# Both layer norms of an attention and routed-FFN layer centred through the weights, their squares summed on ScalarE, with setup and the last batches' stages reordered

**Profile.** One profiled execution on the slowest core, in us unless ns is written; L12 is line 12 of the kernel. 1 busy time (PEld: TensorE's weight loads), 2 busy tenths in 40 slices (PEclk: granted clock), 3 DMA queues, 4 the chain that ended last, 5 costly groups with the idle time before them and its releaser, 6 DMA issues.

```text
span 932.6 us, 14890 instructions
## 1 busy us (share of the span) xinstructions
PE 802.3 (86%) x4363; PEld 579.2 (62%) x4363; DVE 822.0 (88%) x1191; ACT 619.0 (66%) x2700; POOL 694.1 (74%) x411
## 2 busy tenths in 40 slices
PE   6387877777999999989999899999999999888584
PEld 3175665556667666766667766776676666774443
DVE  4999999999999999999999999999999999982101
ACT  1457666656887688857885688748986689544131
POOL 4459878897878788977988798987798888812603
PEclk9999899998999999999999999999999999999888
DMA  2300000110010111110111111110111000010200
GB/s 60 113 12 24 24 24 23 35 40 30 24 35 29 53 35 40 33 44 24 46 34 40 32 35 40 35 53 23 35 35 58 29 29 24 20 40 34 69 1 22
DMA packets 30004, 33.50 MB, mean 36 GB/s; under 512 B 4526, under 2 KB 27164, under 8 KB 29924
## 3 DMA queue, kind: packets, MB, share of 16 engines
q1 hardware_dynamic: 24550, 23.25, 7.9%
q0 software_dynamic: 4608, 8.51, 2.6%
q10 hardware_dynamic: 766, 0.79, 0.3%
HBM read 15.64 MB, written 21.17 MB: 39 GB/s over the span
## 4 chain that ended last, share of the span: by engine, by line
DVE 55%; issue 28%; PE 9%; ACT 4%; POOL 2%; DVEq 1%; DMA 0%; POOLq 0%; SPq 0%; ACTq 0%
DVE logits L617 28%; DVE pv_prod L637 9%; DVE psD L628 3%; DVE beats L705 3%; DVE bn L645 2%; PE psF L371 2%; PE psF L362 2%; PE psO L312 2%; DVE psD L625 2%; DVE rank_junk L707 2%; ACT expo L451 1%; DVE plus_sb L659 1%; DVE qk_prod L681 1%; PE psW L303 1%; DVE mv L653 1%
## 5 line engine op out<-in xcount | busy, mean ns | idle before, releaser
L553 POOL TENSOR_TENSOR qk_prod<-q_sb,kv_sb 128x3584 f32<-128x3584 f32 (+2 forms) x64 | 496.5, 7757 | 26.6 <-ACT kv_sb L432 16.2
L312 PE MATMUL psO<-ident,pv_prod 128*128 128x128 f32 x2048 | 264.5, 288 | 73.7 <-DVE pv_prod L637 73.1
L451 ACT ACTIVATE expo<-logits,neg_max 128x16 f32<-128x16 f32 x1024 | 298.8, 294 | 22.1 <-DVE neg_max L620 21.8
L312 PEld LDWEIGHTS psO<-ident,pv_prod 128*128 128x128 f32 x2048 | 244.0, 149 | 109.7 <-issue 77.7
L637 DVE TENSOR_TENSOR pv_prod<-psD,kv_sb 128x2048 f32<-128x2048 f32 x128 | 292.0, 2282 | 2.2
L617 DVE TENSOR_REDUCE logits<-qk_prod 128x256 f32<-128x4096 f32 x64 | 282.5, 4413 | 0.2
L451 ACT ACTIVATION_READ_ACCUMULATOR expo<-logits,neg_max 128x1 f32 x1024 | 192.3, 188 | 0.0
L496 POOL TENSOR_TENSOR row_sb<-var,minus_half 128x2 f32<-128x2 f32 x64 | 45.8, 716 | 114.5 <-DVE var L666 114.4
L362 PE MATMUL psF<-chosenT,w_sb 128*128 128x512 f32 x256 | 117.8, 606 | 3.2 <-ACT chosenT L475 1.9
L371 PE MATMUL psF<-w_sb,hidT 128*128 128x256 f32 x512 | 119.1, 386 | 0.0
L371 PEld LDWEIGHTS psF<-w_sb,hidT 128*128 128x128 f32 x512 | 94.7, 190 | 15.4
(11 more groups left out here) (94 smaller groups left out, 905.6 us busy)
## 6 DMA issues: line engine op xcount, KB each, us to landing
xT_sb<-xT SPq DMA_DIRECT2D x64, 128.0 KB, 2.0
out<-out_sb SPq DMA_DIRECT2D x64, 128.0 KB, 2.0
chosen_x<-chosen_dram SPq DMA_DIRECT2D x8, 524.0 KB, 4.1
w_sb<-W SPq DMA_DIRECT2D x2, 1024.0 KB, 6.5
chosen_dram<-row_sb,route POOLq DMA_INDIRECT x64, 2.3
out<-plus_sb,target POOLq DMA_INDIRECT x32, 2.5
wq_sb<-Wq ACTq DMA_DIRECT2D x1, 257.0 KB, 3.2
wout_sb<-Wout ACTq DMA_DIRECT2D x1, 256.0 KB, 4.9
```

The source lines that it names most:

```text
L312: mm = pe.matmul(psO[:, a * P:(a + 1) * P], pv_prod[:, g * D + a * P:g * D + (a + 1) * P], ident[:], start=(g == 0 and a == 0), stop=(g == ...
L451: e = nc.scalar.activation(expo[:, u, h * H:(h + 1) * H], logits[:, u, h * H:(h + 1) * H], ACT.Exp, bias=neg_max[:, u, h:h + 1], accum_out ...
L553: pool.tensor_tensor(products(T, 0, hp), heads(q_sb[:, T % QR, 0:hp * DH], 0, hp), keys(T, 0, hp), ALU.mult).then_inc(qk_pool, 1)
```

**Timings so far.**

- time, median of 3 runs: 933.02 us (932.67 to 933.4)
- profiled execution: 934.41 us, span 932.6 us
- PE / PEld busy: 802.3 us (86%) / 579.2 us (62%)
- DVE busy: 822.0 us (88%)
- ACT busy: 619.0 us (66%)
- POOL busy: 694.1 us (74%)
- TensorE clock granted, mean: 0.969

**Task.**

```python
q = x @ Wq + bq;  kv = (x @ Wdown + bdown) @ Wup + bup        # 16 heads of 16
att = softmax(einsum('bthd,btgd->bthg', q, k) / 4)             # heads against heads of one token
y = layernorm(x + einsum('bthg,btgd->bthd', att, v) @ Wout + bout)
scores = y @ w_router
top = top_k(scores, 512)                                       # in each batch of 1024
z = y;  z[top] += sigmoid(scores[top]) * (gelu(y[top] @ W1 + b1) @ W2 + b2)
out = layernorm(z)                                             # (v - mean) / sqrt(var + 1e-5)
```

**Change tried.** The mean of a row is taken out before the row exists. `Wout` is centred over its output columns on ScalarE in iteration 2, `W2` in iterations 4 to 11, the two biases on VectorE, and the residual x loses its mean through one more column of `Wq` (width 258 in place of 257), which comes out as an entry of `q_sb` and goes in as the bias of the copy of the row. So no row has a mean, no shifts are kept, and rows in DRAM are 260 wide in place of 262. The sum of squares of a row is taken by a `Square` activation with an accumulator; VectorE makes both variances of the first norm from it in one instruction, and GpSimd that of the second. Squares of the second norm run one iteration after their row, in the last two batches in the same one.

In setup, `prepare()` runs before the first iteration in place of inside iteration 1, TensorE's first products do not wait for the biases, and one `Exp` runs before the loop. The chosen rows are loaded in four transfers with a semaphore each. `plan` deals the stages of the last three batches out anew.

```diff
@@ -47,18 +47,25 @@

         r = TB * b + RANK
         tiles, hidden, rows = list(range(TB)), list(range(FT)), list(range(KS))
+        usual = {"route": r + 1, "scatter": slots(tiles, r + 1, 2), "load": r + 4, "turn": r + 5,
+                 "hidden": slots(hidden, r + 6, 2), "rows": slots(rows, r + 10, 1), "norm": {r + 15: rows},
+                 "put": slots(rows, r + 16, 2)}
+        if b == B - 3:
+            usual["rows"] = {r + 10: [0], r + 11: [1, 2], r + 12: [3]}
+            usual["norm"], usual["put"] = {r + 14: rows}, {r + 15: rows}
+        if b == B - 2:
+            usual["scatter"] = slots(tiles, r + 1, 3)
+            usual["load"], usual["turn"] = r + 3, r + 4
+            usual["hidden"] = {r + 5: hidden[0:3], r + 6: hidden[3:5], r + 7: hidden[5:6], r + 8: hidden[6:8]}
+            usual["rows"] = slots(rows, r + 9, 1)
+            usual["norm"] = usual["put"] = slots(rows, r + 10, 1)
         if b == B - 1:
-            return {"route": r + 1, "scatter": {r + 1: tiles}, "load": r + 1, "turn": r + 4,
-                    "hidden": {r + 5: hidden}, "rows": slots(rows, r + 6, 1), "norm": slots(rows, r + 7, 1),
-                    "put": slots(rows, r + 7, 1)}
-        if b == B - 2:
-            return {"route": r + 1, "scatter": slots(tiles, r + 1, 2), "load": r + 4, "turn": r + 5,
-                    "hidden": {r + 6: hidden[:3], r + 7: hidden[3:]}, "rows": slots(rows, r + 8, 1),
-                    "norm": {r + 10: [0, 1], r + 11: [2], r + 12: [3]},
-                    "put": {r + 10: [0, 1], r + 11: [2], r + 12: [3]}}
-        return {"route": r + 1, "scatter": slots(tiles, r + 1, 2), "load": r + 4, "turn": r + 5,
-                "hidden": slots(hidden, r + 6, 2), "rows": slots(rows, r + 10, 1), "norm": {r + 14: rows},
-                "put": slots(rows, r + 15, 2)}
+            usual["scatter"], usual["load"], usual["turn"] = {r + 1: tiles}, r + 1, r + 4
+            usual["hidden"], usual["rows"] = {r + 5: hidden}, slots(rows, r + 6, 1)
+            usual["norm"] = usual["put"] = slots(rows, r + 7, 1)
+        return usual
...
         return [b for b in range(B) if plans[b][stage] == i]
+    def due_square(i):
+        return [(b, s) for b in range(B) for s in plans[b]["rows"].get(i if b >= B - 2 else i - 1, ())]
...
-                    sp.dma_start(chosen_x[:, b % 2, :, :], chosen_dram[b % 2].rearrange("(s p) d -> p s d", p=P)
-                                 ).then_inc(chosen_loaded[b % 2], 16)
+                    for s in range(KS):
+                        sp.dma_start(chosen_x[:, b % 2, s, :], chosen_dram[b % 2][s * P:(s + 1) * P, :]
+                                     ).then_inc(chosen_loaded[b % 2][s], 16)
...
-                    pe.wait_ge(router_step, 6)
+                    pe.wait_ge(router_step, 7)
+                    pe.wait_ge(wout_centred, KD)
                 wait(pe, resid_ready, T)
-                bias_rows(psW, E, E)
+                bias_rows(psW, BW, E)
...
+            nc.scalar.activation(gate_exp[:], warm_sb[:], ACT.Exp)
...
-                    nc.scalar.activation(row_sb[:, T % YR, 0:E], psW[:, 0:E], ACT.Copy).then_inc(resid_ready, 1)
+                    nc.scalar.activation(row_sb[:, T % YR, 0:E], psW[:, 0:E], ACT.Identity,
+                                         bias=q_sb[:, T % QR, QE - 1:QE]).then_inc(resid_ready, 1)
...
+                T = tile(i, 4)
+                if T is not None:
+                    act.wait_ge(resid_ready, T + 1)
+                    wait(act, stats1_ready, T - 1)
+                    wait(act, squared1, T)
+                    nc.scalar.activation(square_junk[:], row_sb[:, T % YR, 0:D], ACT.Square,
+                                         accum_out=squares1[:, T % 2:T % 2 + 1]).then_inc(squared1, 1)
...
-                    nc.scalar.activation(out_sb[:, T % OR, :], row_sb[:, T % YR, 0:D], ACT.Identity,
-                                         bias=row_sb[:, T % YR, OSHIFT:OSHIFT + 1],
+                    nc.scalar.activation(out_sb[:, T % OR, :], row_sb[:, T % YR, 0:D], ACT.Copy,
                                          scale=row_sb[:, T % YR, OSCALE:OSCALE + 1]).then_inc(out_ready, 1)
+                for b, s in due_square(i):
+                    act.wait_ge(plus_ready, b * KS + s + 1)
+                    wait(act, squared2, b * KS + s)
+                    nc.scalar.activation(square2_junk[:], plus_sb[:, s, :], ACT.Square,
+                                         accum_out=squares2[:, s:s + 1]).then_inc(squared2, 1)
                 for b, s in due("norm", i):
-                    act.wait_ge(shift2_ready, b * KS + s + 1)
-                    nc.scalar.activation(plus_sb[:, s, :], plus_sb[:, s, :], ACT.Identity, bias=shift2[:, s:s + 1],
+                    act.wait_ge(rstd2_ready, b * KS + s + 1)
+                    nc.scalar.activation(plus_sb[:, s, :], plus_sb[:, s, :], ACT.Copy,
                                          scale=rstd2[:, s:s + 1]).then_inc(final_ready, 1)
...
+                if i == 2:
+                    act.wait_ge(router_step, 6)
+                    for a in range(KD):
+                        nc.scalar.activation(square_junk[:], wout_sb[:, a, 0:D], ACT.Copy, accum_out=w_sums[:, a:a + 1]
+                                             ).then_inc(wout_summed, 1)
+                        act.wait_ge(wout_summed, a + 1)
+                    nc.scalar.activation(neg_w_mean[:, 0:KD], w_sums[:, 0:KD], ACT.Copy, scale=-1.0 / D
+                                         ).then_inc(wout_summed, 1)
+                    act.wait_ge(wout_summed, KD + 1)
+                    for a in range(KD):
+                        nc.scalar.activation(wout_sb[:, a, 0:D], wout_sb[:, a, 0:D], ACT.Identity,
+                                             bias=neg_w_mean[:, a:a + 1]).then_inc(wout_centred, 1)
+                if 4 <= i < 4 + FT:
+                    f = i - 4
+                    g = KD + f
+                    act.wait_ge(rest_loaded, 48)
+                    wait(act, w2_centred, f)
+                    nc.scalar.activation(square2_junk[:], w2_sb[:, f, :], ACT.Copy, accum_out=w_sums[:, g:g + 1]
+                                         ).then_inc(w2_summed, 1)
+                    act.wait_ge(w2_summed, 2 * f + 1)
+                    nc.scalar.activation(neg_w_mean[:, g:g + 1], w_sums[:, g:g + 1], ACT.Copy, scale=-1.0 / D
+                                         ).then_inc(w2_summed, 1)
+                    act.wait_ge(w2_summed, 2 * f + 2)
+                    nc.scalar.activation(w2_sb[:, f, :], w2_sb[:, f, :], ACT.Identity, bias=neg_w_mean[:, g:g + 1]
+                                         ).then_inc(w2_centred, 1)
...
+                    pool.wait_ge(squared2, b * KS + s1)
+                    pool.tensor_scalar(var2[:, s0:s1], squares2[:, s0:s1], 1.0 / D, EPS, ALU.mult, ALU.add
+                                       ).then_inc(var2_ready, s1 - s0)
                     pool.wait_ge(var2_ready, b * KS + s1)
                     pool.tensor_tensor(rstd2[:, s0:s1], var2[:, s0:s1], minus_half[:, s0:s1], ALU.pow
                                        ).then_inc(rstd2_ready, s1 - s0)
-                    pool.wait_ge(rstd2_ready, b * KS + s1)
-                    pool.tensor_tensor(shift2[:, s0:s1], neg_mean2[:, s0:s1], rstd2[:, s0:s1], ALU.mult
-                                       ).then_inc(shift2_ready, s1 - s0)
...
+                later = bias_sb[:, BW:NB].rearrange("p (s e) -> p s e", e=E)[:, :, 0:D]
+                dve.tensor_reduce(bias_mean[:], later, AX.X, ALU.add).then_inc(bias_step, 1)
+                dve.wait_ge(bias_step, 1)
+                dve.tensor_scalar(bias_mean[:], bias_mean[:], 1.0 / D, None, ALU.mult).then_inc(bias_step, 1)
+                dve.wait_ge(bias_step, 2)
+                dve.tensor_tensor(later, later, bias_mean[:].unsqueeze(2).broadcast_to([1, 2, D]), ALU.subtract
+                                  ).then_inc(bias_step, 1)
...
                               ).then_inc(wq_ready, 1)
-            dve.wait_ge(bias_loaded, 32)
+            dve.wait_ge(bias_loaded, 16)
+            prepare()
...
-                        if c == 0 and A is not None:
-                            dve.wait_ge(resid_ready, A + 1)
-                            wait(dve, mv1_ready, A)
-                            dve.bn_stats(bn1[:], row_sb[:, A % YR, 0:D]).then_inc(bn1_ready, 1)
-                elif A is not None:
-                    dve.wait_ge(resid_ready, A + 1)
-                    wait(dve, mv1_ready, A)
-                    dve.bn_stats(bn1[:], row_sb[:, A % YR, 0:D]).then_inc(bn1_ready, 1)
-                if A is not None:
-                    dve.wait_ge(bn1_ready, A + 1)
-                    wait(dve, shift_ready, A - 1)
-                    dve.bn_aggr(mv1[:, A % 2, :], bn1[:]).then_inc(mv1_ready, 1)
...
-                    dve.wait_ge(mv1_ready, A + 1)
-
-                    dve.tensor_scalar(var1[:, A % 2, 0:1], mv1[:, A % 2, 1:2], EPS, 0.25, ALU.add, ALU.mult)
```

(110 more changed lines are left out.)

40 lines of the change are left out of this document (19 added, 21 removed).

**Forecast.** The prediction took VectorE, busy 98.1 of 100 us, to set the pace in the steady stretch. Savings of 32 us in the loop, 7 in setup and 17 at the end sum to 56 us, giving 877 us, range 857 to 900.

**Outcome.** Change in run time: -3.2%.

The changed kernel takes 903.85 us (900.85 to 905.48) against 933.12 us (932.67 to 933.4): a ratio of 0.968 (0.965 to 0.971), 29.3 us less, where 56 us less were forecast. The profiled execution took 900.85 us, with a span of 899.0 us.

The account below looks back on a forecast made before the run.

Parts of the forecast that it names:

- the reading of VectorE: Loop: without the norms' statistics on VectorE a tile loses about 0.5 us, a second-norm row about 0.68 us.
- 32 in the loop over the tiles: Loop: 32 us saved, counted out of 49 us by VectorE alone, as TensorE and ScalarE come near the pace.
- 7 in setup: Setup: preparation on VectorE, done before the first tile, overlaps the first projections and saves 7 us.
- 17 at the end: After the last tile: ranking the last batch first removes a 13.85 us routing wait; scatter and load overlap; 17 us.
- the one about ScalarE: Loop: ScalarE gains a square of about 0.5 us per tile and comes close to the pace in Gelu iterations.
- VectorE's 49 us: Loop, by VectorE alone: some 30 us over 60 tiles from the first norm, 19 us for 28 second-norm rows.
- TensorE's own work: Loop: it stays, with about 5 us idle per 100 us, so TensorE takes the pace over in part.
- The rival that was named: Loop: Square shares no table with Exp and Gelu; two 1.28 us loads per tile, about 960 us; unlikely (slower: 0.04).

**Why the prediction was right in direction and too large.**

The direction was right, and so was the reading of VectorE: where nothing else interfered an iteration got 0.54 us shorter (12.24 to 11.70), and one with a feed-forward row another 0.5 us (13.37 to 12.32), against the 0.5 and 0.68 us that the distances between starts had given. The size was wrong: 29.3 us came where 56 were forecast, 32 in the loop over the tiles, 7 in setup and 17 at the end; the profiled execution has 15.9, 4.4 and 13.3 us. The failing step is the one about ScalarE: with one more square of 0.5 us per tile it was to come only "close to the pace" in the iterations with Gelu, and so 32 of VectorE's 49 us were counted. In fact ScalarE was level with VectorE there already, and with the squares it set the pace itself, at 12.5 us a round against VectorE's 11.6.

**What the time came from.** The shorter time, 933.1 to 903.85 us, has two sources. With the reordering alone, both norms as before, the kernel took 920.7 us: 12.8 us less, by the traces nearly all of it at the end (12.1 us), where the last batch is ranked before the feed-forward rows of the batch ahead of it; the 3.9 us that setup gained were mostly lost in the loop (2.9 us). The other 16.9 us came with the norms, whose statistics left VectorE, which had been busy 98.1 of 100 us.

**What took half of it back: ScalarE in the Gelu iterations.** In four of every eight iterations two of a batch's eight Gelus are made. There ScalarE loads a table for Exp and one for Gelu, 1.28 us each, beside sixteen exponentials and two Gelus (the first of the four needs only the load for Gelu). Its round, from one copy to `oT_sb` to the next, took 12.21 us before the change, level with VectorE's 12.13 to 12.19 us in the same iterations; with the square (0.40 us) and a cheaper output copy (0.59 to 0.49 us) it takes 12.5 us, while VectorE's fell to 11.6. The four rounds of a batch went from 50.2 to 51.4 us: five squares of 0.40 us came in, since one of the second norm stands there too, and 0.76 us went with the shifts. So the change moved the pace from VectorE to ScalarE, and the delay of the four rounds is paid where the first feed-forward row has to wait for the last Gelu: that iteration takes 14.8 us, 13.24 before. That this is the main cause, and not TensorE's load, three runs show. With Identity, which is as long as Gelu (675 and 685 ns) but needs no loads, in its place, the changed kernel took 873.9 us, 29.9 us less, with TensorE 98 to 99% busy; the same edit took only 3.2 us off the kernel before (one run). Measured without the loads, the change is thus worth 930.3 - 873.9 = 56.4 us. That this equals the forecast sum is luck: in the traces of these two the loop saves 41.8 us and not 32, setup 3.6 and not 7, the end 11.7 and not 17. And with only the first norm's squares in the Gelu iterations left out, the changed kernel took 892.5 us, 11.4 us less.

The Trainium skill asks, in "ScalarE: Activation LUTs", section "Table sets: the hidden batching unit", that activations be batched by table set. The runs agree that the loads cost time: the kernel has 26 before Gelu and 24 before Exp (of 52 in all), 1283 ns each, as many after the change as before, and without them it took 29.9 us less. No run here batches the Gelus.

**The share of the busy time misled.** ScalarE's 76.6 us of 100 is a mean over iterations with and without 3.8 us of loads and Gelus. The spare time lay in the iterations without them, and the square cost in the ones that had none to spare. The trace of the kernel before showed it, in one round of 12.21 us with both loads in it:

```profile
549.13 0.38 ACT L400 ACTIVATE oT_sb<-psO 128x256 f32<-128x256 f32 x1
...
552.81 1.28 ACT L451 ACT_TABLE_LOAD   x1
...
558.89 1.28 ACT L459 ACT_TABLE_LOAD   x1
...
561.34 0.39 ACT L400 ACTIVATE oT_sb<-psO 128x256 f32<-128x256 f32 x1
```

**TensorE's clock.** In the profiled execution the granted clock fell to half, 1.2 in place of 2.4 GHz, in the Gelu iterations of the last three of the six batches that have theirs inside the loop, after waits of TensorE for ScalarE of 2.4 us. Such a batch took 102.2 to 102.3 us against 98.8 us; an estimate from these is some 10 us for the three. The same wait in the batch before left the clock at full, so the runs do not say what decides it. With no loads on ScalarE the clock stayed at 1.00 from 300 to 800 us. TensorE's own work, which the prediction took to set the pace in part, held back little: without the loads on ScalarE the loop was 43 us shorter than before, of the 49 us of VectorE's sum.

**Setup: 4.4 us in place of 7.** The forecast was that the preparation on VectorE, done before the first tile, overlaps the first projections. It did move ahead, but part of it still ran beside GpSimd's first two products of q and k and waited for them: a cast that takes 0.55 us alone took 5.81, and the filling of the token numbers 4.64 us in place of 0.66. The kernel before had lost as much to two other instructions (4.17 and 6.53 us, where their like take 0.35 and 0.95), which the prediction took for work.

**End: 13.3 us in place of 17.** The forecast was that the last batch is ranked first, so that its rows travel to DRAM and back beside the other batch's work. Counted from the end of TensorE's sum of the last tile's products with v, the last batch's hidden layer began 17.0 us earlier (50.8 us behind it before, 33.8 after), which is the forecast. Given back were 2.4 us between the last sum of logits on VectorE and that sum, and 1.3 us behind the start of the hidden layer.

**The rival that was named did not happen.** It was that Square needs a table of its own, with two more loads in each tile and some 960 us. Here Square runs between Exp and Gelu with no load: 26 loads at Gelu and 24 at Exp, the same as before.

**What to carry to other kernels.**

When work goes from the busiest engine to one that looks three quarters busy, don't read the share: take that engine's round, from one instruction to the same one an iteration later, in the kind of iteration where it has most to do, and compare it with the busiest engine's new round. If it is level already, the move buys little there. Work that is free while another engine sets the pace can become a cost once that engine is faster: here ScalarE's table loads were worth 3.2 us before the change and 29.9 us after it. And where two engines wait for each other, reordering one of them may only move the wait: with ScalarE's copy to `oT_sb` put ahead of its Gelus, TensorE's idle 2.4 us became 2.0 us a few instructions later, and 6.6 of the 29.9 us came back.

**What the runs showed of the hardware.**

Some VectorE instructions with all operands in SBUF wait until a GpSimd product that runs beside them is over: in setup the cast of 1x772 ended 0.4 us after GpSimd's product (12.78 + 5.81 = 18.59 against 18.18 us), the eight `tensor_scalar` 0.5 us after the next one (24.77 against 24.27 us). Others beside the same products were not held up (a `tensor_reduce` of 128x128 took 0.28 us at 19.64), and the loop's own instructions don't show it. The Trainium skill states, in "SBUF — State Buffer", section "SBUF: two separate sides", that VectorE, in some of its instructions, and GpSimd share a pair of ports that whichever starts first holds to the end of its instruction; these two rows agree.

The granted clock fell to 0.50 (540 to 545 us) after an idle stretch of TensorE of 2.40 us between busy ones, and with ScalarE's copy put ahead of its Gelus to 0.59 on average between 443 and 446 us, after 2.00 us idle; in the changed kernel it stayed at 1.00 from 440 to 450 us, after the same 2.40 us.

A change of table costs ScalarE the load of 1283 ns and little more: in the kernel before, 1.31 us lie from the end of the last exponential (558.88 us) to the start of the Gelus (560.19).
